# Issuing the shift loads of five head pairs from GpSimd's queue instead of SyncE's

## Chip, cores and metric

One Trainium2 chip, all 8 cores, each running the same program on its own batch element with no traffic between cores. The metric is device microseconds of the slowest core, the median over several executions. The profile is one execution, read on its slowest core (core 4).

## What is computed

One transformer layer on a batch of 8 sequences of 512 tokens and 128 channels, one sequence per core: attention with 16 heads of 8 channels and a relative position bias, then a gated feed-forward layer, both on layer-normalised input and added back.

```python
scores = einsum('bhqd,bhkd->bhqk', q, k) / sqrt(8)
attn   = softmax(scores + bias[None], axis=-1)      # bias: 32 buckets of relative position
x = x + (einsum('bhqk,bhkd->bhqd', attn, v) merged) @ wo.T + bo
x = x + sigmoid(xr @ W_r) * (square(relu(xk @ W_k)) @ W_v)
```

## The kernel before

The 16 heads go in 8 pairs, p = 0 to 7. For each pair TensorE computes the scores twice. First come 8 tiles of maximum scores (`max_scores`, L599, into `ps_max`): four blocks of 128 queries for two heads. VectorE adds the bias and reduces each tile to a row maximum (`maximum`, L1060, into `maxes`); there are two `ps_max` banks, so TensorE is at most two tiles ahead of VectorE. Then the scores are computed again the other way round (`exp_scores`, L652 and L659, into `ps_exp`), with the negative row maximum, the *shift*, as two more rows of the contraction, and ScalarE takes the exponential (`exponentials`, L866). Last, `p_v` (L687) multiplies with the values.

The order on each engine is written out by a list of ticks: in tick t TensorE does max tile t, and in the ticks that carry one the half of an exponential unit and a `p_v` step. Pair p's last max tile is in tick 8p+7.

The shift has to come from columns (one query a partition) into two rows of `q_stack`. For pairs 0, 1 and 7 this is done through PSUM without a DMA. Pairs 2 to 6 go another way:

- GpSimd splits the maxima into two bf16 parts (`split_shift(p)`, L1259 and L1260), when all 8 tiles of the pair are done.
- TensorE transposes them (`transpose_shift`, L629) in tick 8p+10.
- ScalarE copies the result to `shift_rows[p % 2]`, 16 partitions of 128 values (`copy_shift`, L849), which raises `shift_copied`.
- SyncE waits for `shift_copied` and issues one 4 KB DMA from `shift_rows` into two partitions of `q_stack` (`load_shift`, L487), which raises `shift_loaded[p % 2]`.
- TensorE waits for `shift_loaded` ahead of the pair's first L652 tile, in tick 8p+14. Behind that wait stands everything TensorE has left, so the max tile of the next tick too.

SyncE's queue does nothing but issue DMAs, in program order. After the loads of the constants, the images and the weights it runs this loop, so that the loads of pair p+2 (`k_stack`, two of `q_stack`, `bias_tab`: 320 KB) stand behind the shift of pair p-1:

```python
for p in range(FIRST_LOADED, PAIRS - 1):        # 2 to 6
    if p + FIRST_PAIRS < PAIRS:
        load_k_stack(p + FIRST_PAIRS); load_q_stacks(p + FIRST_PAIRS); load_tab(p + FIRST_PAIRS)
    load_shift(p)
```

After it come `pack_output` (L493) and the stores. GpSimd's queue in the same stretch is `split_shift(p)` for p = 1 to 7, with `prepare_ffn_weights` after p = 3, `add_bias_rows` after p = 5 and `multiply_inverse(0)` (L1270) after p = 6. GpSimd issues no DMA.

Of the kernel before, what the change touches and what calls it, by code (L numbers as in the profile page):

```python
# [23 lines left out]
PAIRS = HEADS // 2  # L24
# [16 lines left out]
SHIFT_ROW = MAX_ROWS  # L41
SHIFTS = 2
# [84 lines left out]
FIRST_LOADED = 2  # L127
# [86 lines left out]
def attention_ffn_program(nc, x, weights, wo_rows, columns, rel_bias, onehot, fconst, bconst, qconst,  # L214
                          select_bits, y):
    ctx = ExitStack()
    with ctx:
        def sb(name, shape, dt=F32):
            return ctx.enter_context(nc.sbuf_tensor(name, shape, dt))
# [4 lines left out]
        def sem(name):  # L224
            return ctx.enter_context(nc.semaphore(name))
# [35 lines left out]
        q_stack = sb("q_stack", [P, HEADS, LEN], BF16)  # L261
# [8 lines left out]
        shift_rows = [sb(f"shift_rows{n}", [4 * NB, P], BF16) for n in range(2)]  # L270
# [78 lines left out]
        shift_split, shift_transposed, shift_copied = sem("shift_split"), sem("shift_transposed"), sem("shift_copied")  # L349
        shift_loaded = [sem(f"shift_loaded{n}") for n in range(2)]  # L350
# [103 lines left out]
        def _(sp):  # L454
            def load_tab(p):
                sp.dma_start(bias_tab[:, 2 * p:2 * p + 2, TAB_BAND:TAB_ZERO], bass.AP(
                    bias_line_dram.tensor, 2 * p * LINE + TAB_BAND - BAND_AT,
                    [[1, P], [LINE, 2], [1, TAB_ZERO - TAB_BAND]])).then_inc(tab_loaded[p], 16)
# [17 lines left out]
            def load_k_stack(p):  # L476
                sp.dma_start(k_stack[0:MAX_ROWS, p, :], image[1][2 * p:2 * p + 2].rearrange("a r t -> (a r) t")
                             ).then_inc(stacks_loaded[p], 16)

            def load_q_stacks(p):  # L480
                for a in range(2):
                    sp.dma_start(q_stack[QK_ROWS * a:QK_ROWS * (a + 1), 2 * p + a, :], image[0][2 * p + a]
                                 ).then_inc(stacks_loaded[p], 16)

            def load_shift(p):
                sp.wait_ge(shift_copied, p - FIRST_LOADED + 1)
                sp.dma_start(q_stack[SHIFT_ROW:SHIFT_ROW + SHIFTS, 2 * p:2 * p + 2, :],  # L487
                             shift_rows[p % 2][:, :]).then_inc(shift_loaded[p % 2], 16)

            def pack_output(g):  # L490
                sp.wait_ge(o_normed, g + 1)
                for j in range(GH):
                    sp.dma_start(o_packed[QUAD * j + HD * g:QUAD * j + HD * (g + 1), :],  # L493
                                 o_t[g][QUAD * j:QUAD * j + HD, :]).then_inc(o_packed_loaded, 16)
# [45 lines left out]
            for p in range(FIRST_LOADED, PAIRS - 1):  # L540
                if p + FIRST_PAIRS < PAIRS:
                    load_k_stack(p + FIRST_PAIRS)
                    load_q_stacks(p + FIRST_PAIRS)
                    load_tab(p + FIRST_PAIRS)
                load_shift(p)
            sp.wait_ge(o_packed_zeroed, 1)
            for g in range(PACKED_GROUPS):
                pack_output(g)
# [442 lines left out]
        def _(dve):  # L991
# [120 lines left out]
            for a in range(2):  # L1112
                nc.vector.tensor_copy(q_stack[0:MAX_ROWS, a, 0:P], ps_exp[a][0:MAX_ROWS, 0, 0:P]
                                      ).then_inc(first_q_stacked, 1)

            _, first, end = PIECES[-1]
            dve.wait_ge(qk_less, len(PIECES))
            nc.vector.tensor_copy(parts[:, 0, 1, first:end], qk_f[:, 0, first:end]).then_inc(qk_mid, 1)
# [74 lines left out]
        def _(pool):  # L1193
            chain = [0]

            def link(ins):
                chain[0] += 1
                ins.then_inc(setup_pool, 1)
                pool.wait_ge(setup_pool, chain[0])
# [50 lines left out]
            def split_shift(p):  # L1250

                n = p % 2
                pool.wait_ge(maxed, TILES * (p + 1))

                if p - 2 in DIRECT_PAIRS:
                    pool.wait_ge(rows_transposed, 2 * (p - 2) + 2)
                elif p > 2:
                    pool.wait_ge(shift_transposed, p - 2 - FIRST_LOADED + 1)
                link(nc.gpsimd.tensor_copy(shift_parts[n][:, 0, :, :], maxes[n][:, :, :]))  # L1259
                nc.gpsimd.tensor_tensor(shift_parts[n][:, 1, :, :], maxes[n][:, :, :], shift_parts[n][:, 0, :, :],  # L1260
                                        ALU.subtract).then_inc(shift_split, 1)
                pool.wait_ge(shift_split, p + 1)

            split_shift(0)

            nc.gpsimd.memset(o_packed[:, :], 0.0).then_inc(o_packed_zeroed, 1)

            def multiply_inverse(g):
                pool.wait_ge(inverse_spread, sum(SPREAD_PIECES[:g + 1]))
                nc.gpsimd.tensor_tensor(o_t[g][:, :], o_t[g][:, :], inverse_wide[:, :], ALU.mult).then_inc(o_normed, 1)  # L1270

            def add_bias_rows():
                pool.wait_ge(proj_bias_ready, 1)
                pool.wait_ge(wo_loaded, 16)
                last_rows = wo_packed[0:HD + 1, LAST_ROWS, :]
                nc.gpsimd.tensor_tensor(last_rows, last_rows, bias_rows[:, :], ALU.add).then_inc(bias_added, 1)

            def prepare_ffn_weights():
                pool.wait_ge(ffn_loaded, 16)
                link(nc.gpsimd.tensor_scalar(mu_less[:, :], col_sb[:, 3:5], -1.0, 1.0, ALU.mult, ALU.add))  # L1280
                nc.gpsimd.tensor_scalar(mixed_w[:, 0, :], w_sb[:, FK, :], col_sb[:, 4:5], None, ALU.mult)
                nc.gpsimd.tensor_scalar(mixed_w[:, 1, :], w_sb[:, FK, :], mu_less[:, 1:2], None, ALU.mult)
                nc.gpsimd.tensor_scalar(w_sb[:, FV, :], w_sb[:, FV, :], 0.5, None, ALU.mult).then_inc(ffn_weights_ready, 1)

            for p in range(1, PAIRS):
                split_shift(p)
                if p == 3:
                    prepare_ffn_weights()
                if p == 5:
                    add_bias_rows()  # L1290
                if p == PAIRS - 2:
                    multiply_inverse(0)
# [39 lines left out]
```

## Time and profile before

| | us |
|---|---|
| median of 3 runs | 93.27 (93.16 to 94.81) |
| the profiled execution | 92.36 |
| its span, core 4 | 90.6 |
| spans of the 8 cores | 87.7 to 90.6 |

| engine (core 4) | busy us | share |
|---|---|---|
| TensorE | 82.4 | 91% |
| VectorE | 69.8 | 77% |
| ScalarE | 59.1 | 65% |
| GpSimd | 27.7 | 31% |

The span runs from the first to the last instruction of a core. Busy time of TensorE is modelled and overlaps, so the stalls are read from the idle time that a row shows in square brackets. A DMA's row is the time its issue takes on the queue; the transfer follows it.

### The profile page before, as it was taken

The page shows a single profiled execution, that of the slowest core. Times are in us where ns is not written, and L with a number is a line of the kernel's source. Part 1 is how long each engine was busy: PE and PEld are TensorE (multiplying, and loading weights), DVE is VectorE, ACT ScalarE, POOL GpSimd, SP SyncE. Part 2 cuts the span into 40 slices and gives each one's busy share as a digit, 9 for nine tenths or more (in the row PEclk, how much of TensorE's full clock was granted, in tenths as well). Part 3 has the DMA queues.
Part 4 walks back from the last instruction along what each step waited for, and adds up shares of the span by engine and source line. Part 5 has one row for each costly group of instructions (what it writes and reads, how often), then busy time and mean ns, then how long its engine had stood idle before and what let it go on. Part 6 is the DMA issues. An engine that isn't in the chain of part 4 may idle for free.

```text
span 90.6 us, 3010 instructions; the slowest of 8 cores (87.7 to 90.6 us)
## 1 busy us (share of the span) xinstructions
PE 82.4 (91%) x1218; PEld 46.9 (52%) x1218; DVE 69.8 (77%) x221; ACT 59.1 (65%) x92; POOL 27.7 (31%) x60
## 2 busy tenths in 40 slices
PE   5999999999999899569999999999999899999940
PEld 2243744445435344147646555446566597955930
DVE  4588088998899998828998999999957704886760
ACT  0576592467789986419798779897678970058810
POOL 7998958993001010007210011060013340000000
PEclk9999999999999999999999999999999999999999
DMA  2950763881789756943162260000100010000003
GB/s 34 174 151 8 130 154 59 50 216 26 77 146 221 202 107 169 279 62 51 6 111 36 46 93 19 2 11 2 22 14 0 7 25 4 0 0 0 0 0 119
DMA packets 8954, 6.42 MB, mean 71 GB/s; under 512 B 2828, under 2 KB 8844, under 8 KB 8940
## 3 DMA queue, kind: packets, MB, share of 16 engines
q1 hardware_dynamic: 8604, 6.03, 34.5%
q10 hardware_dynamic: 336, 0.20, 0.7%
q8 instruction: 9, 0.15, 0.7%
q14 instruction: 5, 0.04, 0.1%
HBM read 4.60 MB, written 1.48 MB: 67 GB/s over the span
## 4 chain that ended last, share of the span: by engine, by line
PE 52%; DVE 27%; DMA 8%; ACT 5%; issue 3%; DVEq 0%; POOL 0%; SPq 0%
DVE ps_max L1060 18%; PE ps_max L599 9%; PE ps_out L687 8%; PE ps_exp L652 7%; DMA q_stack<-shift_rows 4%; DMA rb_sb<-rel_bias 4%; ACT probs L866 3%; PE ps_max L560 3%; PE ps_exp L576 3%; PE ps_exp L659 3%; PE ps_max L826 2%; PE ps_misc L687 2%; DVE maxes L1060 2%; PE ps_out L779 2%; PE ps_max L696 2%
## 5 line engine op out<-in xcount | busy, mean ns | idle before, releaser
L1060 DVE CUSTOM_DVE_ANT_0 ps_max<-ps_max,bias_tab 128x512 f32<-128x512 f32 x64 | 42.8, 706 | 4.4 <-PE ps_max L599 3.7
L866 ACT ACTIVATE probs<-ps_exp 128x1024 f32<-128x1024 f32 x32 | 32.5, 1023 | 10.0 <-PE ps_exp L659 9.5
L652 PE MATMUL ps_exp<-q_stack,k_stack 116*32 116x512 bf16 x256 | 26.4, 381 | 2.2 <-DMA q_stack<-shift_rows 2.0
L599 PE MATMUL ps_max<-k_stack,q_stack 96*32 96x512 bf16 x256 | 26.9, 385 | 0.8 <-DVE maxes L1060 0.5
L659 PE MATMUL ps_exp<-band_tab,bc_bits 96*32 96x128 bf16 (+4 forms) x256 | 19.2, 240 | 0.0
L687 PE MATMUL ps_out<-probs,v_sb 128*32 128x256 f32 (+1 forms) x200 | 18.3, 404 | 0.0
L599 PEld LDWEIGHTS ps_max<-k_stack,q_stack 96*32 96x32 bf16 x256 | 7.7, 93 | 13.3 <-DVE maxes L1060 8.8
L1259 POOL CAST shift_parts<-maxes 128x8 bf16<-128x8 f32 x8 | 1.5, 189 | 37.7 <-DVE maxes L1060 18.8
L652 PEld LDWEIGHTS ps_exp<-q_stack,k_stack 116*32 116x32 bf16 x256 | 9.1, 95 | 5.8 <-DMA q_stack<-shift_rows 2.5
L659 PEld LDWEIGHTS ps_exp<-band_tab,bc_bits 96*32 96x32 bf16 x256 | 9.1, 98 | 3.6
L1060 DVE DVE_READ_ACCUMULATOR2_ANT maxes<- 128x1 f32 x64 | 9.0, 140 | 0.0
L687 PEld LDWEIGHTS ps_out<-probs,v_sb 128*32 128x32 f32 x200 | 7.0, 110 | 1.8
L560 PE MATMUL ps_max<-warm 128*64 128x512 bf16 x14 | 6.4, 634 | 0.9 <-DVE warm L1086 0.9
L873 ACT ACTIVATE log_variance<-moments,eps_col 128x2 f32<-128x2 f32 x4 | 1.2, 295 | 7.2 <-DVE moments L1011 7.0
L945 ACT ACTIVATE k_stack<-bc_bits,k_scale 20x512 bf16<-20x512 bf16 x8 | 5.6, 714 | 0.2
L1270 POOL TENSOR_TENSOR o_t<-o_t,inverse_wide 128x512 f32<-128x512 f32 x3 | 3.9, 1292 | 4.6 <-DVE inverse_wide L1081 4.5
L1246 POOL COPY bias_tab<-near_bias 128x768 bf16<-128x768 bf16 x6 | 5.0, 874 | 0.0
L576 PE MATMUL ps_exp<-parts,sel_bits 128*32 128x128 bf16 (+2 forms) x54 | 4.2, 308 | 0.0
L560 PEld LDWEIGHTS ps_max<-warm 128*64 128x64 bf16 x14 | 2.1, 166 | 3.5 <-issue 2.5
L1081 DVE STREAM_TRANSPOSE inverse_wide<-inverse_t 128x128 f32<-128x128 f32 (+2 forms) x8 | 3.5, 435 | 0.2
L922 ACT ACTIVATE q_stack<-ps_exp 96x384 bf16<-96x384 f32 (+1 forms) x4 | 2.2, 539 | 2.1 <-PE ps_exp L576 2.1
L1069 DVE STREAM_TRANSPOSE sums_t<-ps_misc 128x256 f32<-128x256 f32 x1 | 0.5, 450 | 3.7 <-PE ps_misc L687 3.7
(141 smaller groups left out, 113.0 us busy)
## 6 DMA issues: line engine op xcount, KB each, us to landing
bias_tab<-bias_line_dram SPq DMA_DIRECT2D x8, 128.0 KB, 4.8
k_stack<-k_image SPq DMA_DIRECT2D x6, 96.0 KB, 3.0
q_stack<-q_image SPq DMA_DIRECT2D x12, 48.0 KB, 2.6
band_tab<-band_line_dram SPq DMA_DIRECT2D x3, 180.0 KB, 5.6
q_stack<-qconst SPq DMA_DIRECT2D x2, 144.0 KB
w_sb<-weights SPq DMA_DIRECT2D x2, 128.0 KB, 4.5
y<-y_sb SPq DMA_DIRECT2D x2, 128.0 KB, 1.8
k_image<-parts SPq DMA_DIRECT2D x1, 192.0 KB, 4.5
```

The lines of the kernel that those rows point to most:

```text
L560: pe.matmul(bank[0:P // 2, :], warm[:, :], warm[:, :].unsqueeze(1).broadcast_to([P, 2 * LEN // P, P // 2]), start=True, stop=True)
L576: mm = pe.matmul(bank[c * CHUNK:(c + 1) * CHUNK, cols], selection(SEL_Q + ((part * FIRST_PAIRS + p) * 2 + a) * MAX_ROWS, c), parts[:, 0, p ...
L599: mm = pe.matmul(ps_max[n % 2][c * CHUNK:(c + 1) * CHUNK, :], q_stack[0:MAX_ROWS, 2 * p + a, first:first + CHUNK], k_stack[0:MAX_ROWS, p, ...
L652: pe.matmul(ps_exp[e % 2][c * CHUNK:(c + 1) * CHUNK, a, :], k_stack[0:EXP_ROWS, p, first:first + CHUNK], q_stack[0:EXP_ROWS, 2 * p + a, :] ...
L659: mm = pe.matmul(ps_exp[e % 2][c * CHUNK:(c + 1) * CHUNK, a, kb * P:kb * P + width], bits(slice(0, PARTS * CHUNK), BC_CHUNK, CHUNK), band, ...
L687: mm = pe.matmul(bank[32 * j:32 * j + 32, first:end], v_sb[:, kb, GH * g + j, :], probs[g % 2][:, j // 2, j % 2, kb, first:end], start=kb ...
L866: nc.scalar.activation(probs[g % 2][:, p % 2, :, kb, :], ps_exp[e % 2][:, :, :], ACT.Exp).then_inc(exped, 1)
L945: nc.scalar.activation(k_stack[MAX_ROWS:EXP_ROWS, p, :], bits(slice(MAX_ROWS, EXP_ROWS), BC_KEYS, LEN), ACT.Copy, scale=k_scale[MAX_ROWS:E ...
L1060: nc.vector.tensor_tensor_reduce(ps_max[n % 2][:, :], ps_max[n % 2][:, :], window, 1.0, -3.0e38, ALU.add, ALU.max, maxes[p % 2][:, a, qb:q ...
L1081: nc.vector.transpose(inverse_wide[:, b.start * QUAD:b.stop * QUAD], inverse_t[:, b].unsqueeze(2).broadcast_to([P, b.stop - b.start, QUAD] ...
L1246: nc.gpsimd.tensor_copy(tab, near).then_inc(late_tab_filled, 1)
L1270: nc.gpsimd.tensor_tensor(o_t[g][:, :], o_t[g][:, :], inverse_wide[:, :], ALU.mult).then_inc(o_normed, 1)
```

## The change

`load_shift` moves from SyncE's program to GpSimd's, with the same wait, the same source and destination and the same semaphore. GpSimd runs it right after `split_shift(p)`. In SyncE's loop the wait is gone, so the loads of pairs 4 to 7 follow each other there.

```diff
@@ SyncE
-            def load_shift(p):
-                sp.wait_ge(shift_copied, p - FIRST_LOADED + 1)
-                sp.dma_start(q_stack[SHIFT_ROW:SHIFT_ROW + SHIFTS, 2 * p:2 * p + 2, :],
-                             shift_rows[p % 2][:, :]).then_inc(shift_loaded[p % 2], 16)
...
                     load_tab(p + FIRST_PAIRS)
-                load_shift(p)
@@ GpSimd
+            def load_shift(p):
+                pool.wait_ge(shift_copied, p - FIRST_LOADED + 1)
+                pool.dma_start(q_stack[SHIFT_ROW:SHIFT_ROW + SHIFTS, 2 * p:2 * p + 2, :],
+                               shift_rows[p % 2][:, :]).then_inc(shift_loaded[p % 2], 16)
...
             for p in range(1, PAIRS):
                 split_shift(p)
+                if FIRST_LOADED <= p < PAIRS - 1:
+                    load_shift(p)
                 if p == 3:
                     prepare_ffn_weights()
```

## Rows read from the trace of the kernel before

**Rows 1.** The page's first line: span of the slowest core.
```profile
span 90.6 us, 3010 instructions; the slowest of 8 cores (87.7 to 90.6 us)
```
**Rows 2.** View of the cores: span, mean granted TensorE clock.
```profile
core 0: 89.4 us, clock 0.994
...
core 4: 90.6 us, clock 1.000
```
**Rows 3.** Chain that ended last, core 4: start, us, what.
```profile
35.51 3.81 DMA q_stack<-shift_rows
```
**Rows 4.** TensorE timeline, pair 2's first L652 on core 4, then core 0.
```profile
39.37 0.40 PE L652 MATMUL ps_exp<-q_stack,k_stack 116*32 116x512 bf16 x4 [1.95 <-DMA q_stack<-shift_rows]
...
38.16 0.40 PE L652 MATMUL ps_exp<-q_stack,k_stack 116*32 116x512 bf16 x4 [0.71 <-DMA q_stack<-shift_rows]
```
**Rows 5.** SyncE's queue, core 4: start, duration of the issue, tile.
```profile
34.38 0.43 SPq L456 DMA_DIRECT2D bias_tab<-bias_line_dram  x1
35.51 0.76 SPq L487 DMA_DIRECT2D q_stack<-shift_rows  x1
...
37.71 1.35 SPq L456 DMA_DIRECT2D bias_tab<-bias_line_dram  x1
43.44 0.66 SPq L487 DMA_DIRECT2D q_stack<-shift_rows  x1
...
49.40 0.62 SPq L487 DMA_DIRECT2D q_stack<-shift_rows  x1
...
55.79 6.61 SPq L487 DMA_DIRECT2D q_stack<-shift_rows  x2
...
61.79 0.62 SPq L487 DMA_DIRECT2D q_stack<-shift_rows  x1
```
**Rows 6.** TensorE weight loads and matmuls, pair 3's first L652.
```profile
45.28 0.10 PEld L652 LDWEIGHTS ps_exp<-q_stack,k_stack 116*32 116x32 bf16 x4 [0.24 <-DMA q_stack<-shift_rows]
...
45.29 0.44 PE L652 MATMUL ps_exp<-q_stack,k_stack 116*32 116x512 bf16 x4
```
**Rows 7.** DMA view, 56.8 to 57.8 us: 40 slices of 25 ns; the queue's packets.
```profile
GB/s 0 0 0 0 0 0 0 0 0 10 31 31 31 31 31 0 0 0 0 0 0 0 0 0 0 0 0 0 0 0 0 0 0 0 0 0 0 0 0 0
...
q1 hardware_dynamic: 18, 0.00, 2.0%
```
**Rows 8.** DMA view, 36 to 37 us: packets of 16 engines; then 43 to 47.
```profile
DMA packets 335, 0.33 MB, mean 335 GB/s; under 512 B 65, under 2 KB 335, under 8 KB 335
...
q1 hardware_dynamic: 294, 0.22, 34.2%
```
**Rows 9.** Busy time by stretch: window, length, PE, PEld, DVE, ACT, POOL.
```profile
48.80:58.50 9.70, 9.70 (x215) 5.70 (x205) 9.53 (x32) 7.76 (x11) 0.83 (x3) 1.00 0.22 39
```
**Rows 10.** TensorE, then VectorE, around pair 4's first L652.
```profile
51.63 0.39 PE L652 MATMUL ps_exp<-q_stack,k_stack 116*32 116x512 bf16 x4
...
51.98 0.40 PE L599 MATMUL ps_max<-k_stack,q_stack 96*32 96x512 bf16 x4
...
52.70 0.67 DVE L1060 CUSTOM_DVE_ANT_0 ps_max<-ps_max,bias_tab 128x512 f32<-128x512 f32 x1
```
**Rows 11.** TensorE, then VectorE, around pair 5's first L652.
```profile
57.72 0.40 PE L652 MATMUL ps_exp<-q_stack,k_stack 116*32 116x512 bf16 x4
...
58.02 0.43 PE L599 MATMUL ps_max<-k_stack,q_stack 96*32 96x512 bf16 x4
...
58.64 0.72 DVE L1060 CUSTOM_DVE_ANT_0 ps_max<-ps_max,bias_tab 128x512 f32<-128x512 f32 x1
```
**Rows 12.** TensorE, then VectorE, around pair 6's first L652.
```profile
64.09 0.39 PE L652 MATMUL ps_exp<-q_stack,k_stack 116*32 116x512 bf16 x4
...
64.45 0.40 PE L599 MATMUL ps_max<-k_stack,q_stack 96*32 96x512 bf16 x4
...
65.16 0.67 DVE L1060 CUSTOM_DVE_ANT_0 ps_max<-ps_max,bias_tab 128x512 f32<-128x512 f32 x1
```
**Rows 13.** GpSimd timeline, core 4, the multiplication after pair 6's split, then pair 7's split.
```profile
60.03 1.29 POOL L1270 TENSOR_TENSOR o_t<-o_t,inverse_wide 128x512 f32<-128x512 f32 x1
...
65.94 0.19 POOL L1259 CAST shift_parts<-maxes 128x8 bf16<-128x8 f32 x1 [4.62 <-DVE maxes L1060]
```

## The prediction

> **What bounds the kernel now.** I read the page's first line and the view of the cores first: core 4 ends last at 90.6 us, core 0 at 89.4, both at the full clock or nearly [rows 1, 2]. Then the chain that ended last. From 23 to 76 us it alternates between TensorE and VectorE, which feed each other through two `ps_max` banks, with one foreign piece of size: a shift load of 3.81 us [rows 3]. It is that of pair 2 (pairs count from 0). The timeline shows TensorE idle for 1.95 us ahead of that pair's first L652, and on core 0 for 0.71 us [rows 4]. Without this stall core 4 would end at 90.6 - 1.95 = 88.65 and core 0 at 89.4 - 0.71 = 88.69: it is what sets these two apart.
>
> Why that one load is slow is seen in SyncE's queue. It is issued at 35.51, right behind pair 4's loads, the last at 34.38 [rows 5]. The other four shift loads are issued when nothing is in flight. Pair 5's is issued at 55.79; its packets move from 57.03 to 57.18 [rows 7]. Pair 3's, issued at 43.44, releases TensorE's weight load at 45.28 [rows 5, 6]: 1.84 us from issue to use, against 39.37 - 35.51 = 3.86 for pair 2. So a lone load costs 1.84, and pair 2's spent 2.0 us in a queue.
>
> **What is left over now.** The change makes each load differently slow, so each pair's slack counts. A weight load takes 0.10 [rows 6] and must be done when the matmul can start.
>
> - Pair 2: TensorE was ready at 39.37 - 1.95 = 37.42. A lone load gives 35.51 + 1.84 + 0.10 = 37.45. Slack nil (-0.03).
> - Pair 3: the weight load was already late by 0.24, the matmul not [rows 6]. Slack 0, in a stretch that the chain gives to TensorE, so any delay is lost in full.
> - Pair 4: arrival 49.40 + 1.84 = 51.24, needed by 51.63 - 0.10 = 51.53: 0.29. Behind it the next max tile ends at 51.98 + 0.40 = 52.38 and VectorE takes it at 52.70: another 0.32 [rows 5, 10]. VectorE is the bound there (9.53 of 9.70 us busy [rows 9]), so 0.61 in all is free.
> - Pair 5: arrival 57.63, needed by 57.62: 0. The next max tile ends at 58.45, taken at 58.64: 0.19 free [rows 5, 11].
> - Pair 6: arrival 61.79 + 1.84 = 63.63, needed by 63.99: 0.36. The next max tile ends at 64.85, taken at 65.16: 0.31. So 0.67 free [rows 5, 12].
>
> **The change part by part.** *Removed from SyncE:* five issues of 0.62 to 0.76 us and five waits. Nobody waits for SyncE's issuing itself, so this is worth nothing in itself. The loads of pairs 5 to 7 now follow pair 4's at once: the first at about 34.85 instead of 36.31, the last some 9 us earlier. No row of any engine waits for these loads today, so early arrival gains nothing; if they were late, the pair's first max tile would be.
>
> *Added contention.* These loads keep the DMA engines full while pair 2's shift goes through. At 36 to 37 us 335 packets moved on 16 engines, 21 an engine, 0.048 us each [rows 8]. A lone shift load is 18 packets that take 2.0% of 16 engine-microseconds, 0.32, in 0.15 us: two engines, nine packets each [rows 7]. On GpSimd's queue it has a queue of its own; if every packet of it lets one of the other queue pass, that is 9 x 0.048 = 0.43 us. Bounds: 0 (it is not delayed) and 2.0 (it waits like today). I take c = 0.43. Pair 3's shift, at 43.44, may meet the tail of the burst: the loads of one pair alone kept the engines 34.2% busy from 43 to 47 us [rows 8], so I add 0.34 x 0.43 = 0.15 there. By 49.40 I take it to be over.
>
> *Added on GpSimd:* five DMA issues. No row shows one, so E, what a load takes longer from GpSimd than the 1.84 from SyncE, is the unknown. From below 0: the transfer is the same, and no row gives a reason for a faster start. From above 2.0: the dearest shift load of the trace. GpSimd does in its own instruction what SyncE does in 0.62; the longest single issue in the trace is 1.35, so 1.35 - 0.62 = 0.73 more [rows 5]. I take E = 0.73, in the lower half, as a small instruction of GpSimd takes 0.19 us [rows 13], so its dispatch is no dear thing.
>
> *Queued behind it on GpSimd.* The wait for `shift_copied` now holds up what follows. The worst place is pair 6: issue at 61.79, over at about 61.79 + 1.35 = 63.14, then the 1.29 of `multiply_inverse(0)`, moved from 60.03, to 64.43. Pair 7's split starts at 65.94 [rows 13], so 1.5 us are left, and the packed output that follows the multiplication is needed at 76.2. Cost nothing; without that cover (an issue above 2.8 us) pair 7's split, which is on the chain, would be late.
>
> **The sum.** Removed: -1.95. Pair 2 again: c + E + 0.03 = 1.19. Pair 3: 0.73 + 0.15 = 0.88. Pair 4: 0.73 - 0.61 = 0.12. Pair 5: 0.73 - 0.19 = 0.54. Pair 6: 0.73 - 0.67 = 0.06. Sum -1.95 + 1.19 + 1.60 = +0.84. The profiled 92.36 becomes 93.20; the median of the runs stands 0.91 above that execution, so 93.27 + 0.84 = **94.11 us**. Core 0, with 88.69 without its stall, gets the same 2.79 and ends with core 4. The change trades one queueing delay for five slower issues.
>
> The Trainium skill (DMA: Bandwidth & Descriptors, Latency and other measured facts) gives about 0.6 us to the first byte for a DMA of SyncE and 1 us for one of GpSimd, and says that SyncE's is generally faster. An estimate from it is E = 0.4, the sum -1.95 + 0.86 + 0.55 + 0.21 = -0.33, and 92.9 us. In the trace the first packet comes 57.03 - 55.79 = 1.24 us after the issue, so its 0.6 is not what these rows count.
>
> **Rivals.**
>
> 1. *GpSimd's issue is dear* (slower). By the same sum the change costs 2% (1.87 us) from E = 0.94. At E = 1.5: -1.95 + 1.96 + 1.65 + 0.89 + 1.31 + 0.83 = +4.69, 98.0 us; at the bound 2.0, +7.19, 100.5. For it: four pairs have almost no slack, so an error of E counts four or five times. Against: small instructions start fast there.
> 2. *VectorE keeps GpSimd from writing its descriptors* (slower). If each issue had to wait out one VectorE instruction of 0.72 [rows 11], E would be 0.73 + 0.72 = 1.45: by the same sum +4.44, 97.7 us. Against: with VectorE busy 9.53 of 9.70 us, GpSimd's small instruction keeps its 0.19 us [rows 9, 13]. The Trainium skill (SBUF — State Buffer, the box on VectorE blocking DMA) tells of such a lock while VectorE runs in a two-port mode.
> 3. *GpSimd is as fast as SyncE* (faster). With E = 0 and c = 0 the whole stall of pair 2 goes: -1.95 + 0.03 = -1.92, 91.35 us. With E = 0 and c = 0.43, -1.34, within 2%. For it: the queue is all that makes pair 2 slow. Against: it needs both at their lower bound.
> 4. *The queue is not the cause:* pair 2's load stays at 3.86 us from GpSimd too, as its engines are busy with more loads than today (c = 2.0). Then pair 2 costs 2.76 and the sum is +2.41, 95.7 us. Against: on core 0 the same load in the same burst cost 1.24 us less of stall [rows 4], so how much is queued ahead decides.
>
> **How the numbers follow.** About 2% is what a measurement of this kernel tells from no change. The likeliest case, E from 0.2 to 0.94 with c near 0.43, has 0.50 and its own range is -0.93 to +1.87, 92.3 to 95.1. Rival 1 has 0.26, rival 2 0.07, rival 4 0.04: slower 0.37. Rival 3 has 0.07: faster. The rest, E below 0.2 with some contention, has 0.06 and is within 2%. Same: 0.56. For 8 in 10 the range goes from E = 0.15 (-1.04, 92.2) to E = 1.5 (98.0).
>
> **What would show it.** Right: pair 2's stall on core 4 falls from 1.95 to about 1.2, the cores' stalls there grow alike, and a new idle of 0.7 to 0.9 stands ahead of pair 3's first L652, 0.4 to 0.7 ahead of pair 5's, with little lost at pairs 4 and 6. The load's time from ScalarE's copy to TensorE's use gives E; GpSimd's row of the issue gives its part. SyncE's loads of pairs 5 to 7 should run together from 34.8 us on. Wrong: E read there below 0.2 or above 0.94; shift loads after pair 2's delayed by the burst; a late split of pair 7; or a first max tile that waits for its own loads.

## The result, and the profile after

The changed kernel takes 98.38 us (median of 5 runs, 97.31 to 98.75) against 93.27 for the kernel before (92.87 to 94.81) on the same chip: a ratio of 1.0528, 95% interval 1.0456 to 1.06. It is slower by about 5 us. The comparisons leave disturbed runs out; the profiled execution of after took 98.62 us, inside the range of those that are compared. All eight cores got longer, from 87.7 to 90.6 us before to 92.3 to 96.8.

The page of the slowest core, core 5. After the edit L646 is TensorE's exponential tile (L652 before), L593 its max tile, L843 ScalarE's copy and L1260 GpSimd's load.

```profile
span 96.8 us, 3013 instructions; the slowest of 8 cores (92.3 to 96.8 us)
...
PEclk9999999999999999955699999999999999999997
...
q0 software_dynamic: 160, 0.02, 0.2%
...
L646 PE MATMUL ps_exp<-q_stack,k_stack 116*32 116x512 bf16 x256 | 28.3, 397 | 5.6 <-DMA q_stack<-shift_rows 5.2
...
L1260 POOL DMA_DIRECT2D q_stack<-shift_rows x5 | 3.2, 637 | 15.1 <-ACT shift_rows L843 15.1
```

Two things stand out: 5.2 us of idle time ahead of L646 that a shift load ended, and three of the forty slices in which TensorE's clock was granted at 0.5 to 0.6. The five issues took 0.64 us each on GpSimd. Next the chain that ended last (start, us, what):

```profile
36.21 5.84 DMA q_stack<-shift_rows
...
55.00 0.61 issue
55.63 1.85 DMA q_stack<-shift_rows
...
61.67 0.59 issue
62.27 1.76 DMA q_stack<-shift_rows
...
68.79 1.74 DMA q_stack<-shift_rows
```

Pair 2's load, 3.81 us before [rows 3], takes 5.84. The later ones take 1.74 to 1.85, as on SyncE, but each starts about 0.6 us behind ScalarE's copy: GpSimd reaches its DMA that much later. TensorE's timeline shows what pair 2's load costs, 4.72 us of idle where it was 1.95 [rows 4]:

```profile
42.09 0.62 PE L646 MATMUL ps_exp<-q_stack,k_stack 116*32 116x512 bf16 x4 [4.72 <-DMA q_stack<-shift_rows]
```

SyncE's queue tells what has changed around it (start, time on the queue, tile):

```profile
30.82 0.35 SPq L477 DMA_DIRECT2D k_stack<-k_image  x1
...
34.25 0.42 SPq L456 DMA_DIRECT2D bias_tab<-bias_line_dram  x1
34.72 0.46 SPq L477 DMA_DIRECT2D k_stack<-k_image  x1
...
39.04 0.43 SPq L456 DMA_DIRECT2D bias_tab<-bias_line_dram  x1
70.75 8.88 SPq L488 DMA_DIRECT2D o_packed<-o_t  x8
```

With the waits gone SyncE issues the loads of pairs 4 to 7, four times 320 KB, from 30.82 to 39.5 without a pause. Before, pair 2's shift went out behind pair 4's loads and ahead of pair 5's [rows 5]; now two pairs' loads and more than half of a third's are ahead of it. The DMA view shows how it fares (queue, packets, MB, share of the time of 16 engines): first SyncE's packets (q1) of 36 to 37 us with what was being issued then and how long each took to land, then the packets of 38 to 39 and of 39 to 40, then those of a load that is alone, from 55.4 to 57.9.

```profile
q1 hardware_dynamic: 296, 0.20, 129.8%
...
bias_tab<-bias_line_dram SPq DMA_DIRECT2D x1, 128.0 KB, 5.8
k_stack<-k_image SPq DMA_DIRECT2D x1, 96.0 KB, 4.1
q_stack<-q_image SPq DMA_DIRECT2D x1, 48.0 KB, 6.0
q_stack<-shift_rows POOLq DMA_DIRECT2D x1, 4.0 KB, 5.8
...
q1 hardware_dynamic: 422, 0.28, 97.6%
...
q1 hardware_dynamic: 415, 0.27, 106.4%
q0 software_dynamic: 22, 0.00, 3.0%
...
q0 software_dynamic: 32, 0.00, 1.5%
```

4 KB on its own queue (q0) land no sooner than the 128 KB that SyncE issued in the same microsecond: 5.8 us both. No packet of q0 moved from its issue at 36.21 to 39 us, while q1 moved 296, 281 and 422 in the three microseconds from 36. After the 22 of 39 to 40, the last two of the 32 came after 41 us.

The view of busy time by stretch then shows a cost that no row of before had (window, length, busy time and count of PE, PEld, DVE, ACT and POOL, granted TensorE clock, DMA share, GB/s):

```profile
36.00:42.00 6.00, 1.37 (x28) 0.37 (x18) 2.21 (x8) 1.02 (x1) 0.80 (x1) 0.92 0.96 209
42.00:44.00 2.00, 1.91 (x24) 1.22 (x28) 0.62 (x2) 0.00 (x0) 0.00 (x0) 0.50 0.01 4
44.00:46.00 2.00, 2.00 (x26) 1.65 (x22) 0.71 (x3) 1.74 (x2) 0.38 (x2) 0.50 0.03 8
46.00:48.00 2.00, 2.00 (x29) 1.98 (x24) 0.94 (x4) 1.02 (x1) 0.00 (x0) 0.54 0.00 0
48.00:50.00 2.00, 2.00 (x50) 1.92 (x45) 1.76 (x5) 1.27 (x2) 0.78 (x2) 1.00 0.00 0
```

After the long stall TensorE works at half its clock, 1.2 GHz, until nearly 48 us: 24 to 29 matmuls in 2 us where it does 50 at the full 2.4.

**Where the time went.** I cut both executions at the matmul with which `transpose_shift` of pairs 2 to 6 begins, and at the first matmul of pair 7's shift (us between the cuts):

| | pair 2 to 3 | 3 to 4 | 4 to 5 | 5 to 6 | 6 to 7 | 7 to the end |
|---|---|---|---|---|---|---|
| before, core 4 | 7.63 | 6.32 | 6.04 | 6.42 | 5.41 | 24.13 |
| after, core 5 | 13.05 | 6.50 | 6.27 | 6.91 | 5.38 | 24.08 |
| more | +5.42 | +0.18 | +0.23 | +0.49 | -0.03 | -0.05 |

That is +6.24, less 0.04 by which core 5 reached the first cut earlier: the 6.2 us between the spans (96.8 - 90.6). Each stretch holds the shift load of the pair that it begins with. In the first stretch the stall itself takes 2.77 more (4.72 - 1.95). The rest of that stretch, 7.63 - 1.95 = 5.68 before, is now 13.05 - 4.72 = 8.33: 2.65 us more for the same work, the price of the clock (the experiment with dummies below shows that it is). On all eight cores of after this rest is 7.02 to 8.33, on those of before 5.67 to 5.93. The four other loads cost 0.9 in all.

So the 6.2 are 2.8 of stall, 2.65 of clock and 0.9 of later starts.

### The profile page after: what moved, and what is told of

Its sections match the earlier page's. It is cut to its first block, busy times and chain, and to the rows that moved or that the text cites. A ratio compares the mean times of both kernels' runs of the same rounds, so it can differ in the third digit from the quotient of the medians.

```text
span 96.8 us, 3013 instructions; the slowest of 8 cores (92.3 to 96.8 us)
## 1 busy us (share of the span) xinstructions
PE 85.8 (89%) x1218; PEld 50.3 (52%) x1218; DVE 70.3 (73%) x221; ACT 59.2 (61%) x92; POOL 30.7 (32%) x65
## 2 busy tenths in 40 slices
DMA packets 9023, 6.42 MB, mean 66 GB/s; under 512 B 2888, under 2 KB 8904, under 8 KB 9010
## 4 chain that ended last, share of the span: by engine, by line
PE 55%; ACT 13%; DMA 12%; DVE 10%; issue 6%; DVEq 0%; POOLq 0%; ACTq 0%
DMA q_stack<-shift_rows 12%; ACT probs L860 10%; PE ps_exp L646 9%; PE ps_max L593 8%; PE ps_out L681 7%; PE ps_max L554 7%; DVE ps_max L1054 5%; PE ps_exp L653 3%; PE ps_exp L570 3%; PE ps_max L820 2%; PE ps_misc L681 2%; PE ps_out L773 2%; ACT k_stack L939 2%; PE ps_max L690 2%; PE ps_exp L564 1%
## 5 line engine op out<-in xcount | busy, mean ns | idle before, releaser
L646 PE MATMUL ps_exp<-q_stack,k_stack 116*32 116x512 bf16 x256 | 28.3, 397 | 5.6 <-DMA q_stack<-shift_rows 5.2
L593 PE MATMUL ps_max<-k_stack,q_stack 96*32 96x512 bf16 x256 | 28.8, 399 | 0.6 <-DVE maxes L1054 0.3
L653 PE MATMUL ps_exp<-band_tab,bc_bits 96*32 96x128 bf16 (+4 forms) x256 | 20.5, 247 | 0.0
L681 PE MATMUL ps_out<-probs,v_sb 128*32 128x256 f32 (+1 forms) x200 | 19.8, 426 | 0.0
L646 PEld LDWEIGHTS ps_exp<-q_stack,k_stack 116*32 116x32 bf16 x256 | 10.3, 99 | 10.3 <-DMA q_stack<-shift_rows 7.4
L593 PEld LDWEIGHTS ps_max<-k_stack,q_stack 96*32 96x32 bf16 x256 | 8.7, 97 | 12.4 <-DVE maxes L1054 7.8
L653 PEld LDWEIGHTS ps_exp<-band_tab,bc_bits 96*32 96x32 bf16 x256 | 10.2, 100 | 3.1 <-issue 0.2
L681 PEld LDWEIGHTS ps_out<-probs,v_sb 128*32 128x32 f32 x200 | 7.7, 115 | 1.8 <-ACT probs L860 0.4
L1260 POOL DMA_DIRECT2D q_stack<-shift_rows x5 | 3.2, 637 | 15.1 <-ACT shift_rows L843 15.1
```

The source lines that it names most:

```text
L593: mm = pe.matmul(ps_max[n % 2][c * CHUNK:(c + 1) * CHUNK, :], q_stack[0:MAX_ROWS, 2 * p + a, first:first + CHUNK], k_stack[0:MAX_ROWS, p, ...
L646: pe.matmul(ps_exp[e % 2][c * CHUNK:(c + 1) * CHUNK, a, :], k_stack[0:EXP_ROWS, p, first:first + CHUNK], q_stack[0:EXP_ROWS, 2 * p + a, :] ...
L653: mm = pe.matmul(ps_exp[e % 2][c * CHUNK:(c + 1) * CHUNK, a, kb * P:kb * P + width], bits(slice(0, PARTS * CHUNK), BC_CHUNK, CHUNK), band, ...
L681: mm = pe.matmul(bank[32 * j:32 * j + 32, first:end], v_sb[:, kb, GH * g + j, :], probs[g % 2][:, j // 2, j % 2, kb, first:end], start=kb ...
```

## The experiments

Theory A: the burst is to blame. SyncE's waits held the loads of pairs 5 to 7 back; without them these fill the DMA engines, and pair 2's shift waits behind them whatever queue it is on. The rival: GpSimd's queue is to blame, its loads being slow in themselves. Stalls are TensorE's idle time ahead of pair 2's first exponential tile; their mean over the eight cores is 0.98 us before and 4.24 after.

**Hold SyncE again, keep GpSimd's issue** (edit to the kernel after):

```diff
                     load_tab(p + FIRST_PAIRS)
+                sp.wait_ge(shift_copied, p - FIRST_LOADED + 1)
```

> The change, but SyncE keeps the five waits for shift_copied where they stood, so the loads of pairs 5 to 7 go out as late as before; GpSimd still issues the shift loads. Theory A (the burst of SyncE's loads delays pair 2's shift): pair 2's load falls from 5.8 us to 3 to 4 us from issue to use, TensorE's clock stays at full, and what is left is the later start on GpSimd (about 0.6 us a pair): 94 to 95.5 us. Theory B (GpSimd's queue itself is slow at its first load): pair 2's load stays near 5.8 us with nothing ahead of it, the clock falls, about 98 us.

Measured: 98.05 us, ratio to before 1.0702 (1.0591 to 1.0812). This separated less than I meant it to. The wait ends with ScalarE's copy, the event that GpSimd waits for too, and SyncE is quicker off the mark: on core 5 pair 5's loads go out from 34.28, GpSimd's issue runs from 35.02 to 35.82. So the next pair's loads still get ahead of each shift: pair 2's load takes 2.45 to 3.6 us on seven cores and 6.12 on core 5 (stall 5.00, mean clock 0.964), and pairs 3 to 5 stall too (core 5: 0.67, 0.53, 0.33). I had expected 94 to 95.5 us, and missed: while GpSimd issues, SyncE's waits alone do not bring the time back. That fits a load that suffers from whatever is issued ahead of it; it does not show that the burst is innocent.

**The burst alone, everything on SyncE** (edit to the kernel before; GpSimd issues nothing):

```diff
                     load_tab(p + FIRST_PAIRS)
-                load_shift(p)
+            for p in range(FIRST_LOADED, PAIRS - 1):
+                load_shift(p)
```

> The kernel before, but SyncE issues the loads of pairs 4 to 7 in one go and the five shift loads behind them; GpSimd issues nothing. Theory A: pair 2's shift waits behind the burst on SyncE's queue too, 5 us or more, the stall is over 3 us and the clock falls after it; pairs 3 to 6 have no more stall than before: 96 to 98 us. Theory B: as before, 93.3 us.

Measured: 99.15 us, 1.084 (1.078 to 1.09). Pair 2's stalls are 4.18 to 7.04, mean 5.9; pairs 3 to 6 don't stall. The longest, on core 2, in TensorE's timeline (L653 is the exponential tile here):

```profile
43.21 0.62 PE L653 MATMUL ps_exp<-q_stack,k_stack 116*32 116x512 bf16 x4 [7.04 <-DMA q_stack<-shift_rows]
```

So a loss of this size can arise without any DMA on GpSimd. But most of this stall is not the full engines: the shift is issued only at 39.24, behind all the other issues, and on the mean over the cores 4.33 us after its copy. From issue to use it takes 3.50 on the mean, against 2.89 before (3.92 in transfer on core 2). This run therefore shows the cost of standing behind the burst in one queue, and not that of the burst by itself; the next two do. The stretch from pair 2 to 3 on this core is 15.38, and 15.38 - 7.04 = 8.34, the same as in the changed kernel (8.33): the clock's price again.

**A third queue, with the burst and without it.** ScalarE issues the load right behind its own copy, in the kernel after; then the same with SyncE's waits back.

```diff
@@ copy_shift, ScalarE (load_shift is taken out of GpSimd's program)
                                      ACT.Copy).then_inc(shift_copied, 1)
+                act.wait_ge(shift_copied, p - FIRST_LOADED + 1)
+                act.dma_start(q_stack[SHIFT_ROW:SHIFT_ROW + SHIFTS, 2 * p:2 * p + 2, :],
+                              shift_rows[p % 2][:, :]).then_inc(shift_loaded[p % 2], 16)
@@ SyncE, in the second of the two only
                     load_tab(p + FIRST_PAIRS)
+                sp.wait_ge(shift_copied, p - FIRST_LOADED + 1)
```

> The change, but ScalarE issues each shift load right after its copy instead of GpSimd; SyncE runs on as in the change. Theory A (any queue, the engines are full): pair 2's load takes 5 us or more, the clock falls, 96 to 98 us. Theory B (it is GpSimd's queue): pair 2's load takes about 2 us, 92 to 93.5 us.

> As e3_act_unheld, but SyncE keeps the waits for shift_copied, so no burst. Theory A: pair 2's load still meets pair 4's loads, 3 to 4 us; the other pairs start their load at once after the copy, so no new stalls; an issue of about 0.6 us on ScalarE's queue is hidden: 93 to 94 us. Theory B: pair 2's load about 2 us, 91.5 us.

Measured: with the burst 96.07 us, 1.0468 (1.0329 to 1.0607), mean stall 2.69; with the waits back 93.37, 1.014 (1.0005 to 1.0275), mean stall 1.59. Neither stalls at pairs 3 to 6. Both are where I expected them. The burst, with nothing else changed, costs 2.7 us here. On core 5, with the burst, the chain has pair 2's load, and the DMA view of 39.75 to 40 and of 40 to 40.25 the packets of ScalarE's own queue (q10), none of which moved before 39.75:

```profile
35.43 5.53 DMA q_stack<-shift_rows
...
q10 hardware_dynamic: 10, 0.00, 4.5%
...
q10 hardware_dynamic: 8, 0.00, 3.1%
```

A hardware queue with nothing else on it waits like GpSimd's software queue. The mean of pair 2's load over the cores is 4.54 us from ScalarE and 5.36 from GpSimd. With the start, 0.03 behind the copy against 0.77, that makes up the 1.55 us between the two mean stalls. SyncE's waits are the same in the second of the two and in the run with SyncE held, and the times are 93.37 and 98.05: from ScalarE the load goes out in step with the first of pair 5's loads, from GpSimd behind two of them.

**GpSimd for pairs 3 to 6 only.** Pair 2's load stays on SyncE, with a semaphore of its own (the lines that declare it and wait for it are left out below); behind it SyncE runs free.

```diff
@@ SyncE
                     load_tab(p + FIRST_PAIRS)
+                if p == FIRST_LOADED:
+                    load_shift(p)
@@ GpSimd
-                if FIRST_LOADED <= p < PAIRS - 1:
+                if FIRST_LOADED < p < PAIRS - 1:
                     load_shift(p)
```

> One part alone: pair 2's shift load stays on SyncE where it was, ahead of the loads of pairs 5 to 7, which then go out without waits; GpSimd issues the loads of pairs 3 to 6. Theory A (burst ahead of pair 2's load, then the clock): pair 2's stall is as before (1 to 2 us), the clock holds, and only the later start on GpSimd is paid at pairs 3 to 6, 0.3 to 0.9 us each: 94 to 95 us. Rival (five slower issues are the main cost): 96 us or more.

Measured: 96.59 us (94.95 to 97.51), before beside it 91.27 and 91.53 in the compared runs. I had expected 94 to 95, and missed in three of the four executions. The burst now starts behind pair 2's shift and meets pair 3's: stalls of 0.85 to 3.69 there on seven cores, with a slow clock after the longer ones. On core 5 pair 2 stalls 0.23 and pair 3 3.69. Pair 2's mean stall is 0.85, close to the 0.98 of before. The loss follows the burst from one pair to the next. GpSimd's first DMA has moved along with it, so this run alone does not tell the two apart; the next one does, where GpSimd's first load is pair 2's and pair 3's still stalls.

**Hold the loads until pair 2's shift has landed**, in the kernel after:

```diff
                     load_tab(p + FIRST_PAIRS)
+                if p == FIRST_LOADED:
+                    sp.wait_ge(shift_loaded[0], 16)
```

> The change, but SyncE waits for the landing of pair 2's shift before it issues the loads of pairs 5 to 7, so GpSimd's first load meets only pair 4's loads and what was queued earlier. Theory A: pair 2's load takes 2.5 to 4 us from issue to use, its stall is 1.5 to 2.5 us, the clock falls on few cores or none; pair 3's load meets the burst instead: 94 to 96 us. Rival (GpSimd's first load is slow by itself): load near 5.8 us, 98 us.

Measured: 98.75 us (98.59 to 99.11), again a miss (expected 94 to 96). Pair 2's mean stall falls to 2.11, but pair 3's rises to 2.23. On core 5:

```profile
39.93 0.40 PE L648 MATMUL ps_exp<-q_stack,k_stack 116*32 116x512 bf16 x4 [2.58 <-DMA q_stack<-shift_rows]
...
49.59 0.40 PE L648 MATMUL ps_exp<-q_stack,k_stack 116*32 116x512 bf16 x4 [1.85 <-DMA q_stack<-shift_rows]
```

Both misses have one main cause: I moved the burst, and did not take it apart. And pair 2's 2.11 is still above the 0.98 of before, with no load of pairs 5 to 7 ahead of it: the later start and what is already in flight remain.

**Keep TensorE busy in the stall**, in the kernel after: 16 matmuls on a scratch bank ahead of the wait for pair 2's load.

```diff
+                    if p == FIRST_LOADED:
+                        pe.wait_ge(shift_copied, 1)
+                        keep_warm(ps_misc, 16)
                     if p not in DIRECT_PAIRS:
```

> The change, with 16 more 512-column matmuls on TensorE into a free bank ahead of its wait for pair 2's shift (about 3.5 us of work whose result nobody reads). Theory A: the stall ends at the same time, but TensorE's granted clock stays at full after it, where the changed kernel ran some 5 us at half; the four ticks behind the stall take 2.9 us as before instead of 5.6: 95.5 to 96.5 us. Rival (the clock costs nothing, the time is all in the wait): 98.4 us or more.

Measured: 96.46 us (95.91 to 96.56 in the compared runs). The dummies take 3.64 us. On cores 0, 2, 3 and 4 the load lands under them and the clock stays full; on cores 5 and 6 a stall of 1.85 and 1.88 is left behind them without loss, and on cores 1 and 7 one of 1.93 and 1.94, after which the clock falls all the same. That is the profiled execution, the slowest of the five (98.16); in the four compared ones no core's mean clock is below 0.992. The view by stretch, core 0 and then core 1:

```profile
42.00:44.00 2.00, 2.00 (x49) 1.38 (x45) 2.00 (x7) 1.91 (x4) 0.00 (x0) 1.00 0.72 109
...
44.00:46.00 2.00, 2.00 (x27) 1.70 (x22) 1.00 (x4) 1.54 (x2) 0.38 (x2) 0.50 0.03 8
```

Core 0's stretch from pair 2 to 3 is 9.24 with 3.64 of dummies, and 9.24 - 3.64 = 5.60: the clock's price is gone. With the clock full, GpSimd's later start shows undisturbed in core 0's next stretches: 6.88, 6.20, 6.88 and 5.38 against 6.32, 6.04, 6.42 and 5.41 before, 1.15 us in all.

**Fewer bytes ahead of pair 2's shift**, in the kernel before: two weight loads of 192 KB each go behind it instead of ahead of pair 4's loads. Run on two chips.

```diff
             load_band(GH, HEADS)
-            sp.dma_start(wo_packed[:, :, :], wo_rows).then_inc(wo_loaded, 16)
-            sp.dma_start(w_sb[:, FR:FV + 1, :], weights[:, FR:FV + 1, :]).then_inc(ffn_loaded, 16)
...
                 load_shift(p)
+                if p == FIRST_LOADED:
+                    sp.dma_start(wo_packed[:, :, :], wo_rows).then_inc(wo_loaded, 16)
+                    sp.dma_start(w_sb[:, FR:FV + 1, :], weights[:, FR:FV + 1, :]).then_inc(ffn_loaded, 16)
```

> The kernel before, but the two weight loads that nobody needs early (wo and the feed-forward weights, 384 KB) are issued behind pair 2's shift load instead of ahead of pair 4's loads; GpSimd issues nothing. Theory A (what is queued ahead sets pair 2's load): the load takes 2 to 2.5 us, its stall on the slowest core falls from 1.95 to under 0.7: 91.3 to 92 us. Rival (pair 4's own loads are what it waits for): no change, 92.8 us.

> The same kernel as e8_late_weights, for an interval: 90.5 to 91.3 us, ratio to before about 0.98.

Measured: 90.55 to 91.17 us in the compared runs beside 91.27 and 91.53 for before; on the second chip 90.78 beside 91.36, ratio 0.9964 (0.9934 to 0.9993), where I had expected about 0.98. In the first profile pair 2's stall is gone on six cores and 1.19 and 2.72 on the two others, in the second it is gone on seven and 1.23 on the eighth. So fewer bytes ahead take most of the stall away, and the gain in time is a third of a per cent: the kernel before itself reaches 90.74 to 91.47 on the second chip. It is the fastest version I ran, and it keeps SyncE's issue and SyncE's waits.

**How much burst, how much stall**, in the kernel after: SyncE waits for pair 2's landing only ahead of pairs 6 and 7, so that pair 5's loads alone go early.

```diff
                     load_tab(p + FIRST_PAIRS)
+                if p == FIRST_LOADED + 1:
+                    sp.wait_ge(shift_loaded[0], 16)
```

> The change, but SyncE lets only pair 5's loads (320 KB) go early and holds those of pairs 6 and 7 until pair 2's shift has landed: a dose between e6_pool_landed (none early) and the change (all early). Theory A: pair 2's mean stall lies between theirs (about 2.1 and 4.3 us by core), and pair 3's load meets the rest of the burst: 97 to 99 us. Rival (what is queued behind does not matter): pair 2's stall as in e6_pool_landed.

Measured: 97.43 us, 1.0665 (1.0604 to 1.0727). Pair 2's mean stall is 2.85, between 2.11 with none of the loads early and 4.24 with all: a series in the direction of theory A, though not all measured on one chip. Pair 3's is 0.46.

**GpSimd's queue without any burst**, in the kernel after: the weights go late as above, and SyncE waits for each shift to land before the next pair's loads.

```diff
                     load_tab(p + FIRST_PAIRS)
+                sp.wait_ge(shift_loaded[p % 2], 16 * ((p - FIRST_LOADED) // 2 + 1))
+                if p == FIRST_LOADED:
+                    sp.dma_start(wo_packed[:, :, :], wo_rows).then_inc(wo_loaded, 16)
+                    sp.dma_start(w_sb[:, FR:FV + 1, :], weights[:, FR:FV + 1, :]).then_inc(ffn_loaded, 16)
```

> GpSimd issues the shift loads as in the change, but nothing is queued ahead of them: the wo and feed-forward weights (384 KB) come after pair 2's shift, and SyncE waits for each shift's landing before it issues the next pair's loads. Theory A (GpSimd's queue alone costs only its later start, 0.5 to 0.6 us a load): every load takes 1.8 to 2.5 us from GpSimd's issue, the clock holds, and against e8_late_weights some 0.55 at pair 2, 0.55 at pair 3, 0.2 at pair 4 and 0.5 at pair 5 are lost: 92.3 to 93.2 us. Rival (GpSimd's first load is slow, or its loads are slow while VectorE works): 95 us or more.

Measured: 93.67 us, above the 92.3 to 93.2 that I expected, 1.0263 (1.0182 to 1.0344); pair 2's mean stall 0.86, and a granted clock of 0.992 to 1.000 on every core. Core 6, chain:

```profile
36.26 1.93 DMA q_stack<-shift_rows
...
42.94 2.30 DMA q_stack<-shift_rows
...
50.01 1.79 DMA q_stack<-shift_rows
```

Its stretches are 6.49, 7.40, 6.20 and 7.03, against 5.74, 6.32, 6.03 and 6.43 on core 0 of the kernel with late weights: +2.60. Pair 3's part, 1.08, is the largest, and its load at 42.94 is the one that still meets other loads (2.30 against 1.79). On core 4, where no load takes more than 1.98 from issue to use, the stretches 6.48, 6.88, 6.19 and 6.92 are still 1.95 longer: the later start by itself. So the rival holds a share: with the burst taken apart and the clock full, issuing from GpSimd still ends 2.6% above the kernel before.

**Taken together.** With nothing changed but the burst, ScalarE's version loses 2.7 us. With SyncE's waits in place, going from ScalarE to GpSimd loses 4.7 (98.05 against 93.37): the later start, and the loads that get ahead in it. With the way cleared, the later start alone costs 1.95 (core 4). The changed kernel has both the burst and the later start, and taking back the burst alone did not restore its time (98.05). What the costly runs have in common is loads issued ahead of a shift that TensorE waits for, and the slow clock behind the longer stalls.

## Why the prediction was wrong

I forecast 94.11 us in 92.2 to 98.0, most likely no change that can be measured, and it came out slower by 5.28%. By its steps:

- **What bounds the kernel: right.** Pair 2's load is the sensitive one: it ends TensorE's idle time on seven of the eight cores before (0.34 to 1.95 us) and on all eight after (2.43 to 5.49).
- **Contention, c = 0.43, bounds 0 and 2.0: the step that failed.** I let every packet of the shift's queue "let one of the other queue pass", 9 x 0.048. On core 5 the load takes 5.84 where a lone one takes 1.85, so c was 3.99, nine times the estimate and twice the upper bound. Two errors are in it. The packets did not get through at one wait each: none of q0's moved in the first 2.8 us, where the first of a lone load from GpSimd comes after 1.2 (from SyncE after 1.24 [rows 5, 7]), and the 32 then took 2.1 us where a lone load's take 0.3. And the bound of 2.0 was taken from how pair 2's load waits *today*, behind one pair's loads and the weights, while the same edit puts two pairs' loads and more than half of a third's ahead of it; [rows 8] show the engines already full (335 packets in a microsecond) before the burst is let go. I saw that these loads would run together from 34.8 on and keep the engines full, and still priced that at 0.43.
- **No term for the clock: missing.** The view by stretch shows 2.65 us of it. Before, core 4's stall of 1.95 left the clock at 1.00, so no row of before had a slow stretch after a stall, and I took a stall's price to be its length.
- **E = 0.73: near in size, wrong in kind.** I worked it out as a longer issue (1.35 - 0.62). The four later issues took 0.58 to 0.63, no longer than SyncE's; what was measured is 0.6 of later start and nothing in the transfer (1.74 to 1.85 against 1.84 [rows 5, 6]): 0.5 to 0.6. That the size came near was luck. With 0.55 my own slacks give 0.55 + 0 + 0.36 + 0 = 0.91 for pairs 3 to 6, and the table sums to 0.87. By pair they fit less well: pair 4 pays 0.2 out of slack that I held free, and pair 3 only 0.18 on core 5, where TensorE was running late anyway, but 0.56 where the clock was full (the experiment with dummies). My 0.15 of contention for pair 3 was not needed: the burst is over at 42 us. The Trainium skill (DMA: Bandwidth & Descriptors, Latency and other measured facts) led to an estimate of E = 0.4, about as far below the measured value as mine was above it. From issue to first packet a lone load took 1.2 us from either engine; the difference lies ahead of the issue.
- **What is queued behind the load on GpSimd costs nothing: right.** On core 5 the last issue is over at 69.37, the multiplication follows at 69.39, and pair 7's split at 72.20 waits for VectorE, not for GpSimd:

```profile
68.79 0.58 POOL L1260 DMA_DIRECT2D q_stack<-shift_rows  x1 [2.66 <-ACT shift_rows L843]
69.39 1.29 POOL L1269 TENSOR_TENSOR o_t<-o_t,inverse_wide 128x512 f32<-128x512 f32 x1
72.20 0.19 POOL L1253 CAST shift_parts<-maxes 128x8 bf16<-128x8 f32 x1 [1.52 <-DVE maxes L1054]
```

- **Early arrival of the loads gains nothing: right**; no max tile waited for a load in either execution.

With the measured sizes the sum comes out: 2.77 + 2.65 + 0.87 = 6.29, against 6.2 between the spans.

Of the rivals, the fourth ("the queue is not the cause", chance 0.04) named the mechanism and gave 95.7 us, since it stopped at c = 2.0 like the bound. Its counter-argument, that core 0 paid 1.24 less in the same burst, so "how much is queued ahead decides", is what the runs bear out, and it spoke for the rival: the burst adds to what is queued ahead. The first needed an E above 0.94; E is about 0.55, and the issue itself took 0.58 to 0.80, close to SyncE's 0.62 to 0.76 [rows 5]: it is the start that is late. The second is not seen: the four later issues took 0.58 to 0.63 on core 5, with VectorE busy 0.89 to 1.00 of the microsecond around each. The third fell with c.

The Trainium skill says that DMAs of SyncE, ScalarE and GpSimd run on the same 16 engines and interleave, so that a second issuer saves only the time of issuing (DMA: Bandwidth & Descriptors, Issuing engines are not separate DMA queues). The runs agree: under the burst pair 2's load took 3.5 us and more from GpSimd and from ScalarE; from SyncE, issued behind the burst, it took 2.4 to 4.2. It also says that an engine takes turns between its queues packet by packet (the same page, Queues, rings and completion order). On core 5 the shift's queue got no turn in the first 2.8 us of its issue in the changed kernel and none in 4.3 us from ScalarE; with SyncE held again its first packet came 1.8 after the issue, in a half microsecond in which q1 moved 158. So the queues do take turns, but one turn for each packet is no measure of the wait.

Why GpSimd's load took longer under the burst than ScalarE's once issued (5.36 against 4.54) can be read from the packets of the two traces. On the mean over the cores the packets that carry the 4 KB are through 3.7 us after the issue from GpSimd and 3.8 from ScalarE; but from GpSimd others of 4 and 32 bytes follow until 4.6 (on core 5 of the changed kernel: 3.61 and 4.95). What stays open is why the first packet waits so long: the views do not tell the packets of one engine from those of another.

## What to carry to other kernels

A wait in a queue that issues DMAs does two jobs: it orders its own transfer, and it throttles everything behind it. Before moving it, list what runs ahead once it is gone, and price the short transfer that somebody waits for at the time that the large ones issued in the same microsecond take to land, not at a fair share. A stall of TensorE that grows by some microseconds may be paid twice, so look at the granted clock behind it; and where a small load is late, clearing bytes from ahead of it did more here than giving it another queue.

## What the runs showed of the hardware

- A queue of its own gave the small DMA no precedence: 4 KB took 5.84 us on GpSimd's queue and 5.53 on ScalarE's, and on the latter no packet moved for 4.3 us (35.43 to 39.75).
- The shift's load is 32 packets from GpSimd and 18 from SyncE [rows 7] or ScalarE. That agrees with the Trainium skill (DMA: Bandwidth & Descriptors, Why a DMA increments its semaphore by 16 and not by 1), by which a GpSimd DMA is signalled by all 16 engines and a SyncE one only by those that carry it. In the changed kernel, on core 5, ten of the 32 came after those with the data, the last 1.3 us after.
- The clock's loss comes in steps. The rest of the stretch from pair 2 to 3 (without its stall), over the eight cores of before, of after and of six of the experiments (SyncE held, SyncE free, ScalarE with the burst and without, landing held, pair 5 early), is 5.66 to 5.93 us or 7.02 to 8.34, and never between. A stall's length alone doesn't tell on which side a core falls: 5.68 followed 1.95 on core 4 of before, and 7.30 followed 1.85 on core 7 with the landing held.
